# The 110 products in the fourth column group of the component sums, and another order of TensorE's work in a step

### Which function is being tuned?

```python
def _tp(x0, x1, y0, y1, w000, w011, w101, w110):
    out0 = (einsum('eu,ev,uvw->ew', x0, y0, w000)
            + INV_SQRT3 * einsum('euk,evk,uvw->ew', x1, y1, w110)) / sqrt(fan0)
    out1 = (einsum('eu,evk,uvw->ewk', x0, y1, w011) + einsum('euk,ev,uvw->ewk', x1, y0, w101)) / sqrt(fan1)
    return (out0, out1)

xj0, xj1 = _split(node_features[col])                 # gather
m0, m1 = _tp(xj0, xj1, e0, e1, wm000, ...)            # messages, from the edge's 4 attributes
d0, d1 = _lin(xj0, xj1, lm0, lm1)
agg = segment_sum(_merge(m0 + d0, m1 + d1), row, N)   # scatter
u0, u1 = _tp(x0, x1, a0, a1, wu000, wu011, wu101, wu110)
ud0, ud1 = _lin(x0, x1, lu0, lu1)
out = layernorm(x + node_features + _merge(u0 + ud0, u1 + ud1))
```

### What was edited?

Six of the eight 110 chunks of a tile go into `sums`: one matmul of 32 output columns after each three of the sums, in column group 96 to 127, once into `acc1` and once into `acc0`. `contract_b` stays for the last pair of chunks, now in the middle of step 0 of the next tile. The order of a step becomes `fill_a`, `contract_a`, `fill_b`, `contract_a`, `fill_z`, `sums`, `fill_a`, then all pieces of the step. `U1` holds 128 rows, and a 128x160 matmul with the new constant `place` stands where a 96x96 transpose stood in the pieces ul0 and ul1. `q_used` now counts 2 per pair of chunks.

```diff
             def contract_b(t, m):
                 pe.wait_ge(q_made, t * (S // 2) + (m + 1))
                 for q in range(2):
                     last = pe.matmul(acc0[64 * q:64 * q + 64, 0:T], W110[:, 2 * m + q, :], QB[:, m % 2, q, :],
-                                     start=False, stop=(m == S // 2 - 1))
-                last.then_inc(q_used, 1)
+                                     start=False, stop=True)
+                last.then_inc(q_used, 2)
...
-            def sums(t, s):
+            def sums(t, s, c=None):
                 pe.wait_ge(made, op_after(t, s, 3))
+                if c is not None:
+                    pe.wait_ge(q_made, t * (S // 2) + (c // 2 + 1))
                 for n in range(2):
                     for k in range(3):
                         last = pe.matmul(acc1[32 * k:32 * k + 32, 0:T], sum4[:, 28 - 4 * s:60 - 4 * s],
                                          ZZ[:, s % 2, 3 * n + k, :], start=(s == 0 and n == 0),
                                          stop=(s == S - 1 and n == 1))
-                last.then_inc(z_used, 1)
+                    if n:
+                        last.then_inc(z_used, 1)
+                    if c is not None:
+                        last = pe.matmul((acc1, acc0)[n][96:128, 0:T], W110[:, c, 32 * n:32 * n + 32],
+                                         QB[:, (c // 2) % 2, c % 2, :], start=(c == 0 and n == 0),
+                                         stop=(c == S - 3 and n == 0))
+                        if n:
+                            last.then_inc(q_used, 1)
...
                         if name[1] == "l":
-                            pe.matmul(aux[:, o:o + F0], U0[:, cols(j)], fold[:, :], start=True, stop=True)
-                            last = pe.transpose(aux[:, o + F0:o + C], U1[:, cols(j)], eye[0:96, 0:96])
+                            pe.matmul(aux[:, o:o + C], U1[:, cols(j)], place[:, :], start=True, stop=False)
+                            last = pe.matmul(aux[:, o:o + F0], U0[:, cols(j)], fold[:, :], start=False, stop=True)
...
                     fill_b(t, s, par, fresh)
-                    pieces(s, 0)
+                    if lagging and s != 1:
+                        contract_a(u, v, 1)
                     fill_z(t, s, par, fresh)
+                    if s == 0 and back:
+                        contract_b(u, S // 2 - 1)
                     if s == 1:
                         if back:
                             pe.wait_ge(acc_evac, t * 2)
                         contract_a(u, v, 0)
+                        contract_a(u, v, 1)
                     if lagging:
-                        sums(u, v)
-                    pieces(s, 1)
+                        sums(u, v, s - 2 if s >= 2 else None)
                     if s + 1 < S:
                         fill_a(t, s + 1, 0, par, fresh)
                     elif front:
                         fill_a(t + 1, 0, 0, 1 - par, False)
-                    if lagging:
-                        contract_a(u, v, 1)
-                    pieces(s, 2)
-                    if s % 2 == 0 and lagging:
-                        contract_b(u, (s // 2 - 1) % (S // 2))
+                    for point in range(3):
+                        pieces(s, point)
```

More of the change, by code:

```diff
@@ L62, in constants @@
         "c_fold": (p[:, None] % 64 == np.arange(64)[None, :], "float32"),
+        "c_place": (np.concatenate([p[:, None] - 96 == np.arange(64)[None, :], p[:, None] == np.arange(96)[None, :]], 1),
+                    "float32"),
         "c_sum": (np.arange(60)[None, :] == 28 + p[:, None] // 32, "float32"),
@@ L105, in tail_pos, with build @@
     return Pos((TILES - 1) * NAUX + (2 * NFRONT - NAUX) + len(BACK), BACK)
-def build(nc, x, xT, xQ, idx, srcT, attr, wm, w000, w110, wt, wl, c_sel, c_eyeb, c_eye, c_fold, c_sum,
+def build(nc, x, xT, xQ, idx, srcT, attr, wm, w000, w110, wt, wl, c_sel, c_eyeb, c_eye, c_fold, c_place, c_sum,
           c_earlier, c_dump, out):
@@ L125, in build @@
         fold = sb("fold", [128, 64])
+        place = sb("place", [128, C])
         sum4 = sb("sum4", [128, 60])
@@ L158, in build @@
         U0 = sb("U0", [128, T])
-        U1 = sb("U1", [96, T])
+        U1 = sb("U1", [128, T])
         UL = sb("UL", [P, J, C])
@@ L211, in build @@
         n_out = [sem(f"n_out{b}") for b in range(NB)]
-        NCONST = 7 * 16
+        NCONST = 8 * 16
         srcT_rows = srcT.rearrange("(t j) p -> t j p", j=J)
@@ L227, in _ @@
                          (sel[:, :, :].rearrange("p a b -> p (a b)"), c_sel),
-                         (fold[:, :], c_fold), (sum4[:, :], c_sum), (earlier[:, :], c_earlier), (dump[:, :], c_dump)):
+                         (fold[:, :], c_fold), (place[:, :], c_place), (sum4[:, :], c_sum), (earlier[:, :], c_earlier), (dump[:, :], c_dump)):
                 sp.dma_start(d, c).then_inc(consts_in, 16)
@@ L272, in _ @@
             sp.wait_ge(z_used, TILES * S)
-            sp.wait_ge(q_used, TILES * S // 2)
+            sp.wait_ge(q_used, TILES * S)
             for n in range(NB):
@@ L368, in add_components @@
                 if not (fresh and m < 2):
-                    pool.wait_ge(q_used, t * (S // 2) + (m - 1))
+                    pool.wait_ge(q_used, t * S + (2 * m - 2))
                 pool.tensor_tensor(q, PB[:, g:g + 2, 0, :], PB[:, g:g + 2, 1, :], ALU.add).then_inc(q_half, 1)
@@ L492, in acc_out @@
                 act.wait_ge(z_used, b * S + S)
-                act.wait_ge(q_used, b * (S // 2) + S // 2)
+                act.wait_ge(q_used, b * S + S)
                 act.activation(U0[:, :], acc0[:, 0:T], copy).then_inc(acc_evac, 1)
-                act.activation(U1[:, :], acc1[0:96, 0:T], copy).then_inc(acc_evac, 1)
+                act.activation(U1[:, :], acc1[:, 0:T], copy).then_inc(acc_evac, 1)
             def body(t, par, back, front):
@@ L860, in _ @@
             contract_a(TILES - 1, S - 1, 0)
-            sums(TILES - 1, S - 1)
             contract_a(TILES - 1, S - 1, 1)
             contract_b(TILES - 1, S // 2 - 1)
+            sums(TILES - 1, S - 1)
             tail = tail_pos()
@@ L893 @@
 _INS = ["x", "xT", "xQ", "idx", "srcT", "attr", "wm", "w000", "w110", "wt", "wl",
-        "c_sel", "c_eyeb", "c_eye", "c_fold", "c_sum", "c_earlier", "c_dump"]
+        "c_sel", "c_eyeb", "c_eye", "c_fold", "c_place", "c_sum", "c_earlier", "c_dump"]
 def weight_layouts(w):
```

### Where does the old version spend its time?

The page is one execution under the profiler, slowest core; times in us unless marked ns, Lnnn a source line. Parts: engine busy times, 40 slices in busy tenths (PEclk is TensorE's granted clock), DMA queues, the critical chain, the costliest instruction groups (busy, mean ns, idle before and its releaser), DMA issues.

```text
span 3998.3 us, 53227 instructions
## 1 busy us (share of the span) xinstructions
PE 3549.0 (89%) x17640; PEld 1190.2 (30%) x17689; DVE 3473.3 (87%) x3580; ACT 960.3 (24%) x1875; POOL 1948.1 (49%) x1280
## 2 busy tenths in 40 slices
PE   6999999999999999999999999999999999996555
PEld 2222222222222222222222222222222222223555
DVE  4998998988988988998889889889898898896777
ACT  2222222222222222222222222222222222211555
POOL 4545555555555455465555555554555555532000
PEclk9999999999999999999999999999999999998666
DMA  5601101101001011010010010110110100103887
GB/s 175 217 16 17 20 12 21 17 14 21 15 17 18 15 17 18 15 21 17 12 22 15 16 19 15 17 17 15 20 18 12 21 16 16 19 9 122 295 293 261
DMA packets 110235, 193.28 MB, mean 48 GB/s; under 512 B 14848, under 2 KB 78080, under 8 KB 110080
## 3 DMA queue, kind: packets, MB, share of 16 engines
q1 hardware_dynamic: 63168, 144.73, 10.7%
q0 software_dynamic: 47040, 48.21, 7.7%
HBM read 112.60 MB, written 80.28 MB: 48 GB/s over the span
## 4 chain that ended last, share of the span: by engine, by line
PE 66%; DVE 18%; issue 11%; DMA 3%; ACT 2%; SPq 0%; DVEq 0%; POOL 0%; ACTq 0%; POOLq 0%
PE banks L745 15%; PE banks L760 14%; PE banks L737 9%; DVE arena L631 6%; PE banks L723 5%; PE banks L800 4%; DVE prior L575 4%; PE banks L752 4%; PE banks L793 4%; PE banks L732 3%; DVE arena L623 2%; DMA arena<-xQ_dram 2%; PE banks L808 2%; DVE arena L613 2%; PE banks L797 1%
## 5 line engine op out<-in xcount | busy, mean ns | idle before, releaser
L631 DVE TENSOR_TENSOR arena<-banks,RX 128x3072 f32<-128x3072 f32 x392 | 1313.1, 3350 | 48.0 <-PE banks L738 46.0
L370 POOL TENSOR_TENSOR arena<-arena 128x1024 f32<-128x1024 f32 x196 | 464.9, 2372 | 1200.8 <-DVE arena L623 1200.8
L745 PE MATMUL banks<-arena,W 128*64 128x512 f32 x3136 | 865.7, 631 | 0.0
L760 PE MATMUL banks<-arena,sum 128*32 128x512 f32 x4704 | 812.2, 640 | 0.1
L623 DVE TENSOR_TENSOR arena<-banks,RX 128x1536 f32<-128x1536 f32 x392 | 687.6, 1754 | 32.0
L618 DVE TENSOR_TENSOR arena<-banks,RX 128x1024 f32<-128x1024 f32 x392 | 478.7, 1221 | 226.2 <-PE banks L723 222.0
L613 DVE TENSOR_TENSOR arena<-banks,RX 128x1024 f32<-128x1024 f32 x392 | 477.0, 1217 | 99.3 <-ACT RX L469 94.6
L737 PE MATMUL banks<-RX,WT 64*128 64x512 f32 x784 | 486.5, 703 | 22.6 <-DVE arena L618 22.5
L738 PE MATMUL banks<-XT,WT 64*128 64x512 f32 x784 | 486.5, 703 | 0.0
L372 POOL TENSOR_TENSOR arena<-arena 128x1024 f32<-128x1024 f32 x196 | 463.3, 2364 | 15.4
L469 ACT ACTIVATE RX<-banks 128x512 f32<-128x512 f32 x343 | 205.2, 598 | 925.3 <-PE banks L800 501.6
(11 more groups left out here) (77 smaller groups left out, 3345.3 us busy)
## 6 DMA issues: line engine op xcount, KB each, us to landing
acc<-zeros SPq DMA_DIRECT2D x49, 640.0 KB, 9.4
arena<-acc SPq DMA_DIRECT2D x49, 640.0 KB, 5.7
out_dram<-arena SPq DMA_DIRECT2D x49, 640.0 KB, 3.4
arena<-xT_dram SPq DMA_DIRECT2D x49, 512.0 KB, 4.6
rows<-srcT_dram SPq DMA_DIRECT2D x49, 256.0 KB, 3.3
arena<-xQ_dram SPq DMA_DIRECT2D x49, 128.0 KB, 5.2
G<-x_dram,icur POOLq DMA_INDIRECT x196
XI<-x_dram,icur POOLq DMA_INDIRECT x196, 2.6
```

The lines of the kernel that those rows point to most:

```text
L370: pool.tensor_tensor(q, PB[:, g:g + 2, 0, :], PB[:, g:g + 2, 1, :], ALU.add).then_inc(q_half, 1)
L631: dve.tensor_tensor(ZZ[:, h, :, :].rearrange("p (n k) e -> p n k e", n=2), high[:, 0:2, 0:T].rearrange("p n (k e) -> p n k e", k=1) .to_br ...
L745: last = pe.matmul(acc0[64 * q:64 * q + 64, 0:T], W000[:, 4 * s + i, :], PA[:, s % 2, i, :], start=(s == 0 and half == 0), stop=False)
L760: last = pe.matmul(acc1[32 * k:32 * k + 32, 0:T], sum4[:, 28 - 4 * s:60 - 4 * s], ZZ[:, s % 2, 3 * n + k, :], start=(s == 0 and n == 0), s ...
```

### How fast was the old version?

| | before |
|---|---|
| median of 3 runs | 3999.38 us |
| profiled execution | 4000.11 us, span 3998.3 us |
| TensorE (PE) busy | 3549.0 us (89%) |
| VectorE (DVE) busy | 3473.3 us (87%) |
| GpSimd (POOL) busy | 1948.1 us (49%) |
| ScalarE (ACT) busy | 960.3 us (24%) |
| granted TensorE clock, 100 to 3600 us | 0.95 |

### What happened to the run time?

Run time went up by 6.2%.

The changed kernel takes 4246.76 us (median, 4245.13 to 4248.94) against 3998.34 us for the kernel before on the same chip: ratio 1.062, 95% interval 1.060 to 1.064. That is +248 us, 5.07 us per tile of 49. The forecast was 4235 us.

What follows compares the result with a forecast made beforehand. TensorE was taken to bound the tile loop. Per tile, -3.0 us of removed `contract_b`, +9.8 of waits between pieces and -2 absorbed gave +4.8, times 49 +235 us: 4235 us, range 4120 to 4330.

Steps and rivals of the forecast that it cites:

- TensorE sets the pace: Tile loop: a step takes 9.28 us on TensorE, VectorE's four products 7.54 us; TensorE waits for VectorE only 4.3 us per tile.
- The removed contractions: Three of four `contract_b` per tile go, 1.01 us each, their matmuls in `sums` almost free: -3.03 us per tile, -148 us.
- The matmul that replaced the transpose: The 160-column matmul in place of a transpose adds a few tenths of a microsecond per tile, inside the range.
- The new waits: Steps 1 to 7: three pieces in a row share one PSUM bank, two waits each, 14 x 0.7 = +9.8 us per tile.
- What is absorbed: TensorE's wait for VectorE after its duplicate search in step 1 can absorb about 2 us per tile of the added waits.
- The sum: Per tile, -3.0 + 9.8 - 2 = +4.8 us; times 49 tiles, +235 us, so about 4235 us.
- Fewer changes of array shape: Merged array shapes on TensorE add little: only the aux pieces become neighbours of each other; no size given.
- The other side: Gaps between pieces fall into TensorE's existing waits for VectorE, only removed `contract_b` counts: about 3851 us; faster by over 0.2%: 0.09.

### Why was the prediction right?

**The main cause.** The new order puts the three pieces of a step one behind another. They share one PSUM bank, so each waits until ScalarE has copied the last one out: TensorE idles 0.69 us (0.53 where the copy is the shorter one), 14 times and 9.2 us in a tile of 78.3 us; before, TensorE had no such wait in the tile loop. With the old matmuls kept and only the order changed, the kernel took 4369 us (one run), 373 more than before; with the changed kernel's pieces moved apart again, 3920 instead of 4247 us. The granted clock is not the cause: between 100 and 3600 us it was 0.95 before and 0.96 after. No run gave the pieces a second bank, which would test the shared bank directly.

**TensorE sets the pace.** The forecast took it from a step of 9.28 us in which VectorE's four products need 7.54. That held: with three of four `contract_b` saved and the order left alone, the kernel ran in 3830 us instead of 3996.

**The removed contractions, -3.0 us per tile or -148 us.** The forecast counted three of four `contract_b` at 1.01 us each as gone and their matmuls in the fourth column group as free. With the new matmuls alone and the old order kept, the kernel gained 166 us; in the new order they brought 122. The sums take 1.85 us with the fourth column group and 1.85 without it, so it was right to count it at nothing. The matmul that replaced the transpose was put at a few tenths of a microsecond per tile and left in the range; it takes 0.4 us for each of two pieces, about 39 us in all. That leaves 109 us, near the 122 of the new order and 57 short of the 166 of the old one. There the mean granted clock was 0.940 to 0.944 instead of 0.930 to 0.933, which by estimate is worth about 41 us; the rest is open.

**The new waits, 14 x 0.7 = +9.8 us per tile.** The forecast took two waits in each of steps 1 to 7 at one price. Measured: 14 waits, 9.2 us, since three of them are of 0.53 us. The price came from the start of the old trace, where pieces already stood back to back; the same gap of 0.69 us appeared in the loop.

**What is absorbed, -2 us per tile.** TensorE's waits for VectorE, before `fill_b` and `fill_z`, fell from 229.3 us in the 3500 us from 100 on (208.9 and 20.4, some 47.7 tiles, 4.8 us each) to 114.2 us (81.6 and 32.6, some 44.7 tiles, 2.6 us each): -2.2 us. The forecast meant the wait that VectorE's duplicate search, at the end of its step 1, causes. In the trace of before it stands before `fill_b` of TensorE's step 2, 2.29 and 3.94 us in turn, and it is the one that the gaps filled; the other wait for VectorE, in step 1, grew from 1.7 to 2.3 us.

**The sum.** -3.0 + 0.8 + 9.2 - 2.2 = +4.8 us per tile, measured +5.07; 0.3 us per tile stays without a term. The forecast had the same +4.8, from -3.0 + 9.8 - 2.0: it left the place matmul (+0.8) out of the sum and took the waits 0.6 too long and the absorption 0.2 too small. The terms are right in kind and nearly in size; that their errors cancel is luck.

**Fewer changes of array shape** were given no worth of their own. No run isolates it. The order that has them costs 373 us with the old matmuls, where waits less absorption alone are 9.2 - 2.2 = 7.0 us per tile, 343 us, so no gain is left to see.

**The other side** (gaps that fall only into waits TensorE would have had anyway, 3851 us) fails on size: those waits were 4.8 us per tile, the gaps are 9.2, and the waits stood in two steps of eight. Copying every piece out twice made the kernel 801 us longer (one run), so the copies lie on the path; about half of that is the longer gaps (8.1 us per tile), the other half the same matmuls at a lower clock (9.0 us per tile).

### What carries over to other kernels?

When jobs share one buffer, the work that stands between them is what hides its emptying; an order that groups like with like takes that away. Before regrouping, look for a place in the old trace where two such jobs already stand back to back, usually a prologue: the gap there, times the new neighbours, less what falls into waits that the engine already has, is the price. Change the matmuls and their order in separate steps: here the first alone is 4% faster (3830 us), and the second turned it into 6% slower.

### What did the runs show of the hardware?

Waits of 0.5 to 0.7 us left the granted clock at 0.96 (0.95 before); waits of 1.0 to 1.3 us in the same places brought its mean to 0.86, in the one run that had them. The cost was as large as the added waits themselves: 9.0 us per tile of slower matmuls beside 8.1 us of idling. The Trainium skill, "TensorE: Matmul & The Clock Gate", Part 1, says that the clock is set by how busy TensorE has been of late and falls back to half when it idles; these rows agree in the direction.

In the changed kernel the clock also fell once in each tile that was read, in step 1, behind a wait of 1.59 us for VectorE:

```profile
1705.00:1711.80 6.80, 6.07 (x15) 1.37 (x15) 6.29 (x5) 0.00 (x0) 3.74 (x2) 0.52 0.11 39
1713.70:1724.00 10.30, 8.92 (x61) 3.72 (x59) 9.83 (x11) 2.35 (x5) 2.65 (x3) 1.00 0.00 0
```

The clock is 0.52 in the first window and 1.00 in the second, which holds two of the waits between pieces. In the kernel before it fell in step 2, here behind a wait of 2.29 us:

```profile
1684.80:1691.70 6.90, 6.90 (x26) 2.23 (x23) 5.66 (x3) 0.44 (x1) 0.00 (x0) 0.53 0.00 0
```

In every second tile there it had also fallen in step 1 (0.63 from 1674.0 to 1678.6 us), behind waits of 1.27 and 0.41 us; in the tiles between, the same two waits left it at 1.00.
